# Mamba output products of the first half inside the recurrence, those of the second half inside the next attention

### Which function is being tuned?

```python
    for k in range(d_conv):
        conv = conv + xp[:, k:k + l, :] * conv_w[:, k]
    u = silu(conv)
    ...
    h = dA_t * h + dBu_t                     # over 256 steps in time, 512 channels x 16 states
    y = jnp.einsum('bds,bs->bd', h, C_t)
    ...
    y = jnp.moveaxis(ys, 0, 1) + u * D
    y = y * silu(z)
    return y @ W_out.T                       # 1024 x 512 times 512 x 256

    qk = jnp.einsum('bdm,bdn->bmn', qh, kh) * scale      # next block: 8 heads per batch entry
    sm = jax.nn.softmax(qk, axis=-1)
    ret = jnp.einsum('bmn,bcn->bcm', sm, vh)

x = _layernorm(x + _L0_attn_ref(x, ...), axis=-1)
x = _layernorm(x + _L0_xattn_ref(x, ctx_2048, ctx_2048), axis=-1)
x = _layernorm(x + _L0_ffn_ref(x, L0_ffn_W1, L0_ffn_W2, L0_ffn_W3), axis=-1)
```

### Which lines change?

The output products of tiles 0 to 3 (`OUT_AT`) are made in the last quarter of the recurrence, each in two halves in two neighbouring steps, in bank 7, every four steps; VectorE adds each to X and takes its statistics one step later (`add_half`). The transposes of quarter 2 (`yt` 2) leave steps 5 and 7 of that quarter and run after the loop. Behind the last gate VectorE makes the root and norm of tiles 0 to 3 alone. In the attention TensorE starts with the scores of units 0 and 1, then the last transposes of y and output tiles 4 and 5; tiles 6 and 7 follow in unit 1. VectorE adds them before unit 0 and in unit 1, GpSimd makes their root, and VectorE norms them in unit 3. The probabilities' buffer moves behind the Mamba weights, which are in use longer. Two counts of semaphores that come later are raised by 4 to match (left out below with a call in GpSimd's list of programs).

```diff
@@ -167,9 +167,11 @@
           (1, 11): ("ut", 2, 0), (1, 13): ("ut", 2, 1), (1, 15): ("z", 4),
           (2, 1): ("z", 5), (2, 3): ("z", 6), (2, 5): ("z", 7), (2, 7): ("yt", 0, 0), (2, 9): ("yt", 0, 1),
           (2, 11): ("ut", 3, 0), (2, 13): ("ut", 3, 1), (2, 15): ("yt", 1, 0),
-          (3, 1): ("yt", 1, 1), (3, 5): ("yt", 2, 0), (3, 7): ("yt", 2, 1)}
+          (3, 1): ("yt", 1, 1)}
+
+OUT_AT = {(3, 2 + 4 * i + half): (i, half) for i in range(4) for half in range(2)}
 PLACE = {what: n for n, what in enumerate([("bt", 0), ("ut", 0, 0), ("ut", 0, 1)] + list(BESIDE.values())
-                                       + [("yt", 3, 0), ("yt", 3, 1)])}
+                                       + [("yt", k, j) for k in (2, 3) for j in range(2)])}
 
 
 def quarter(buffer, k):
@@ -307,7 +309,7 @@
         sel = mb["sel3"]
 
 
-        c2 = Region(c_start)
+        c2 = Region(mb_start + pack_words("mamba"))
         PR = view(c2.take(2 * 8 * L)).rearrange("p (i j m n) -> p i j m n", i=2, j=4, m=2)
         PT = view(c2.take(2 * 2 * L)).rearrange("p (i n m) -> p i n m", i=2, n=2)
 
@@ -652,6 +654,8 @@
                     b = 7
                     if what != ("yt", 3, 1):
                         pe.wait_ge(S["side_copied"], PLACE[what])
+                    if what == ("yt", 2, 0):
+                        pe.wait_ge(S["x_added"], 4)
                     if what[0] == "bt":
                         if what[1] == 0:
                             pe.wait_ge(S["bc_copied"], 1)
@@ -688,6 +692,13 @@
                         mm = project_z(7, what[1])
                     mm.then_inc(S["side_ps"], 1)
 
+                def output(i, b, at=0, blocks=range(NBLK)):
+                    for m in blocks:
+                        mm = pe.matmul(psum[:, b, at:at + D], YS[:, m, i * P:(i + 1) * P], w_outT[:, m, :],
+                                       start=(m == 0), stop=(m == NBLK - 1))
+                    if m == NBLK - 1:
+                        mm.then_inc(S["out_ps"], 1)
+
                 pe.wait_ge(ld["ident"], 16)
                 pe.wait_ge(S["xs_copied"], 8)
                 beside(("bt", 0))
@@ -704,23 +715,36 @@
                         turn_term(it)
                     if at in BESIDE:
                         beside(BESIDE[at])
+                    if at in OUT_AT:
+                        i, half = OUT_AT[at]
+                        if half == 0:
+                            pe.wait_ge(S["side_copied"], PLACE["yt", 1, 1] + 1)
+                            if i > 0:
+                                pe.wait_ge(S["x_added"], i)
+                        output(i, 7, 0, (2 * half, 2 * half + 1))
                     if it >= 3:
                         sum_y(it - 3)
                 for it in range(STEPS - 3, STEPS):
                     sum_y(it)
-                beside(("yt", 3, 0))
-                beside(("yt", 3, 1))
-
-                pe.wait_ge(S["side_copied"], len(PLACE))
-                for i in range(NT):
-                    if i >= 2:
-                        pe.wait_ge(S["x_added"], i - 1)
-                    for m in range(NBLK):
-                        mm = pe.matmul(psum[:, 4 + i % 2, 0:D], YS[:, m, i * P:(i + 1) * P], w_outT[:, m, :],
-                                       start=(m == 0), stop=(m == NBLK - 1))
-                    mm.then_inc(S["out_ps"], 1)
-
-            def cross1():
+
+                beside(("yt", 2, 0))
+                beside(("yt", 2, 1))
+
+                def second_half(part):
+                    if part == 0:
+                        beside(("yt", 3, 0))
+                        beside(("yt", 3, 1))
+                        pe.wait_ge(S["side_copied"], len(PLACE))
+                        output(4, 6)
+                        output(5, 7)
+                    else:
+                        pe.wait_ge(S["x_added"], 6)
+                        output(6, 7)
+                        output(7, 7, D)
+
+                return second_half
+
+            def cross1(second_half):
                 pe.wait_ge(ld["ctx"], 16)
 
 
@@ -762,10 +786,16 @@
 
                 scores(0)
                 scores(1)
-                pe.wait_ge(S["x_added"], NT)
+                second_half(0)
                 for u in range(2 * NT):
                     turn_p(u, 0)
                     turn_p(u, 1)
+                    if u == 0:
+                        pe.wait_ge(S["x_added"], 5)
+                    if u == 1:
+                        second_half(1)
+                    if u == 2:
+                        pe.wait_ge(S["x_added"], NT)
                     if u + 2 < 2 * NT:
                         scores(u + 2)
                     weigh(u, 0)
@@ -1177,7 +1207,8 @@
                         down(j - 1)
                 down(TILES - 1)
 
-            for program in (mamba, cross1, swiglu, ttt, cross2, experts):
+            cross1(mamba())
+            for program in (swiglu, ttt, cross2, experts):
                 program()
 
 
@@ -1348,8 +1379,9 @@
                         silu_z(1)
                     if it > 0 and divmod(it - 1, NS) in BESIDE:
                         beside(BESIDE[divmod(it - 1, NS)])
-                beside(("yt", 3, 0))
-                beside(("yt", 3, 1))
+                for k in (2, 3):
+                    beside(("yt", k, 0))
+                    beside(("yt", k, 1))
 
             def cross1():
                 def exps(u, odd):
@@ -1763,6 +1795,14 @@
                                       ALU.mult)\
                        .then_inc(S["y_ready"], 1)
 
+                def add_half(i):
+                    if i == 0:
+                        dve.wait_ge(ld["x"], 16)
+                    dve.wait_ge(S["out_ps"], i + 1)
+                    dve.tensor_tensor(X[:, i, :], X[:, i, :], psum[:, 7, 0:D], ALU.add).then_inc(S["x_added"], 1)
+                    dve.wait_ge(S["x_added"], i + 1)
+                    step(dve.bn_stats(stats[:, i, :], X[:, i, :]))
+
                 input_term(0)
                 for it in range(STEPS):
                     k, st = it // NS, it % NS
@@ -1782,11 +1822,17 @@
                         gate_y(k - 1)
                     if k < 3 and st == 8 + (k == 1):
                         softplus_sum(k + 1)
+                    if OUT_AT.get((k, st - 1), (0, 0))[1] == 1:
+                        add_half(OUT_AT[k, st - 1][0])
+                add_half(3)
                 gate_y(3)
-                dve.wait_ge(ld["x"], 16)
-
-                add_norm(1, lambda i: psum[:, 4 + i % 2, 0:D], leave_last=True,
-                         groups=((0, 4), (4, 8)))
+                settle()
+                for i in range(NT // 2):
+                    step(dve.bn_aggr(mv[:, i, :], stats[:, i, :]))
+                settle()
+                inverse_root(rstd[:, 0:4], mv[:, 0:4, 1], 1.0, LN_EPS).then_inc(S["ln_rstd"], 4)
+                for i in range(NT // 2):
+                    apply_norm(1, i)
 
             def cross1():
                 def columns(u, odd):
@@ -1824,11 +1870,30 @@
 
                 bias(0)
                 normalise(0)
-                apply_norm(1, NT - 1)
+
+                def add_late(i):
+                    dve.wait_ge(S["out_ps"], NT if i >= 6 else i + 1)
+                    at = D if i == 7 else 0
+                    dve.tensor_tensor(X[:, i, :], X[:, i, :], psum[:, 6 if i == 4 else 7, at:at + D], ALU.add)\
+                       .then_inc(S["x_added"], 1)
+                    dve.wait_ge(S["x_added"], i + 1)
+                    step(dve.bn_stats(stats[:, i, :], X[:, i, :]))
+
+                add_late(4)
+                add_late(5)
                 for u in range(2 * NT):
                     if u + 1 < 2 * NT:
                         bias(u + 1)
                         normalise(u + 1)
+                    if u == 1:
+                        add_late(6)
+                        add_late(7)
+                        settle()
+                        for i in range(NT // 2, NT):
+                            dve.bn_aggr(mv[:, i, :], stats[:, i, :]).then_inc(S["ln_var"], 1)
+                    if u == 3:
+                        for i in range(NT // 2, NT):
+                            apply_norm(1, i)
                     if u % 2 == 0 and u >= 2:
                         add(u // 2 - 1)
                     if u % 2 == 1 and u >= 3:
...
@@ -2260,7 +2325,7 @@
 
             def rstd_tile(k, i):
 
-                pool.wait_ge(S["ln_var"], {2: 0, 5: NT}[k] + i + 1)
+                pool.wait_ge(S["ln_var"], {2: 4, 5: NT + 4}[k] + i + 1)
                 inverse_root(rstd[:, i:i + 1], mv[:, i, 1:2], 1.0, LN_EPS).then_inc(S["ln_rstd"], 1)
 
             def mamba():
@@ -2306,6 +2371,11 @@
                                        H[:, it % 3, :].rearrange("p (m t) -> p m t", m=2),
                                        CB[:, it % 4, :].unsqueeze(1).broadcast_to([P, 2, HALF]), ALU.mult)\
                         .then_inc(S["hc_ready"], 1)
+
+            def cross1():
+                late = slice(NT // 2, NT)
```

(2 more changed lines are left out.)

### What did one profiled run look like?

One profiled execution on the slowest core, in us unless ns is written; L12 is line 12 of the kernel. 1 busy time (PEld: TensorE's weight loads), 2 busy tenths in 40 slices (PEclk: granted clock), 3 DMA queues, 4 the chain that ended last, 5 costly groups with the idle time before them and its releaser, 6 DMA issues.

```text
span 1170.3 us, 14644 instructions
## 1 busy us (share of the span) xinstructions
PE 1010.0 (86%) x4522; PEld 665.3 (57%) x4522; DVE 743.4 (64%) x1708; ACT 626.3 (54%) x1595; POOL 527.4 (45%) x734
## 2 busy tenths in 40 slices
PE   7889867887788899988899999989998999988890
PEld 2446555776444346754456666666666656664780
DVE  3679889894788221788477557755775566535334
ACT  6768878991454411244576546754675466510341
POOL 3988798882035661022425142534253423125352
PEclk9769889898887999998999999999999999998895
DMA  3142322330990000100000000000000000004983
GB/s 114 39 135 78 115 72 63 95 99 33 344 285 27 1 1 0 34 1 1 1 1 1 1 1 1 1 1 1 1 1 1 1 1 1 1 1 140 304 259 108
DMA packets 36764, 69.10 MB, mean 59 GB/s; under 512 B 3848, under 2 KB 21260, under 8 KB 35920
## 3 DMA queue, kind: packets, MB, share of 16 engines
q1 hardware_dynamic: 33856, 63.43, 17.2%
q0 software_dynamic: 2256, 4.21, 1.0%
q10 hardware_dynamic: 576, 0.52, 0.1%
HBM read 58.69 MB, written 17.72 MB: 65 GB/s over the span
## 4 chain that ended last, share of the span: by engine, by line
PE 37%; DVE 18%; POOL 7%; issue 7%; ACT 6%; DMA 4%; SPq 0%; POOLq 0%; ACTq 0%; DVEq 0%
PE psum L1067 6%; PE psum L1043 5%; PE psum L969 5%; PE psum L795 5%; PE psum L935 5%; DMA rows_to<-arena 3%; DVE arena L1982 2%; PE psum L1056 2%; ACT arena L1363 2%; PE psum L803 2%; DVE arena L1993 2%; POOL arena L2305 2%; DVE arena L1817 2%; POOL rows_of L2398 1%; DVE arena L1984 1%
## 5 line engine op out<-in xcount | busy, mean ns | idle before, releaser
L2305 POOL TENSOR_TENSOR arena<-arena 128x1024 f32<-128x1024 f32 x64 | 154.9, 2443 | 31.6 <-PE psum L628 20.5
L2349 POOL TENSOR_TENSOR arena<-arena 128x512 f32<-128x512 f32 x48 | 53.5, 1115 | 235.6 <-DVE arena L1961 235.0
L1067 PE MATMUL psum<-arena 128*128 128x256 f32 x512 | 122.2, 380 | 5.7 <-ACT arena L1555 5.7
L1043 PE MATMUL psum<-arena 128*128 128x512 f32 x256 | 120.8, 594 | 5.2 <-ACT arena L1497 3.0
L1067 PEld LDWEIGHTS psum<-arena 128*128 128x128 f32 x512 | 96.4, 189 | 45.0 <-issue 26.9
L1982 DVE TENSOR_REDUCE arena<-psum 128x1 f32<-128x512 f32 x128 | 87.8, 686 | 52.3 <-PE psum L1043 52.1
L1555 ACT ACTIVATE arena<-psum 128x512 f32<-128x512 f32 x128 | 74.1, 598 | 65.5 <-PE psum L1056 63.8
L1778 DVE TENSOR_TENSOR_SCAN arena<-arena,psum 128x1024 f32<-128x1024 f32 x39 | 88.2, 2276 | 22.8 <-PE psum L648 17.9
L1539 ACT ACTIVATE arena<-psum,arena 128x512 f32<-128x512 f32 x128 | 98.4, 780 | 0.0
L1056 PE MATMUL psum<-arena 128*128 128x128 f32 x512 | 75.4, 278 | 13.4 <-DVE arena L1993 7.8
L1955 DVE TENSOR_TENSOR arena<-arena 128x512 f32<-128x512 f32 x48 | 33.2, 692 | 73.7 <-issue 28.6
(11 more groups left out here) (291 smaller groups left out, 2181.0 us busy)
## 6 DMA issues: line engine op xcount, KB each, us to landing
arena<-bc_rows SPq DMA_DIRECT2D x64, 256.0 KB, 3.1
arena<-experts_of SPq DMA_DIRECT2D x31, 384.0 KB, 4.1
experts_of<-in_moe SPq DMA_DIRECT2D x3, 2048.0 KB, 22.2
arena<-in_attn SPq DMA_DIRECT2D x1, 5408.0 KB, 25.4
rows_of<-arena SPq DMA_DIRECT2D x1, 3983.5 KB, 42.1
arena<-in_ffn SPq DMA_DIRECT2D x1, 3136.0 KB, 10.2
arena<-in_in SPq DMA_DIRECT2D x4, 512.0 KB, 5.3
arena<-in_ctx SPq DMA_DIRECT2D x1, 2048.0 KB, 9.7
```

What stands on the lines that cost most here:

```text
L1043: mm = pe.matmul(bank(2 * (h % 2) + m), QTR[:, h, m * P:(m + 1) * P], KTR[:, h // 4, :], start=True, stop=True)
L1067: mm = pe.matmul(psum[:, 6, 0:L], v[:, (h // 4) * HD:(h // 4 + 1) * HD], PT5[:, kt, :], start=(kt == 0), stop=(kt == KT - 1))
L2305: pool.tensor_tensor(HC[:, it % 3, :].rearrange("p (m t) -> p m t", m=2), H[:, it % 3, :].rearrange("p (m t) -> p m t", m=2), CB[:, it % 4 ...
```

### What were the times without the change?

| | |
|---|---|
| median of 3 runs | 1172.6 us (1172.44 to 1175.31) |
| the profiled execution, its own time | 1172.24 us |
| its span in the trace | 1170.3 us |
| mean granted TensorE clock | 0.936 |
| TensorE (PE) busy | 1010.0 us, 86% |
| VectorE (DVE) busy | 743.4 us, 64% |
| ScalarE (ACT) busy | 626.3 us, 54% |
| GpSimd (POOL) busy | 527.4 us, 45% |
| VectorE scans, `tensor_tensor_scan` (L1778), 64 | 145.4 us, 2.3 each |
| GpSimd products with C (L2305), 64 | 154.9 us, 2.44 each |

### What was predicted before the run?

VectorE was taken to set the pace in the recurrence's last quarter, with a serial 29.0 us behind the last gate. The terms -18.5 + 3 + 5.5 gave -10 us, gain shaded slightly: 1163 us, range 1158 to 1168.5.

### Faster or slower?

Change in run time: -0.71%.

The kernel became faster, by less than forecast. With the change the median is 1167.01 us (1162.70 to 1170.98, 9 runs), before it on the same chip 1175.31 us (1171.64 to 1182.03, 9 runs); the ratio is 0.9929, 95% interval 0.9906 to 0.9951. A second measurement of the two unchanged kernels, with new traces, gave 0.9926 (0.9891 to 0.9962). The forecast was 1163 us.

What follows compares the result with a forecast made beforehand.

Steps and rivals of the forecast that it cites:

- The saving behind the gate: From the last gate to the first turned probabilities: 10.5 us instead of 29.0, so 18.5 us saved.
- The root and first norm: Behind the last gate: four tiles need only aggregates, root and first norm, 3.1 us.
- the scores: Between the first norm and the first turned probabilities: attention scores, estimated at 2 us.
- the two output tiles: Before the first turned probabilities: two output tiles on TensorE, 3.75 us.
- the transposes with their copies: Before the first turned probabilities: the last transposes and their copies, 1.7 us.
- The cost in the recurrence: In the last quarter: adds with statistics on VectorE and stalls from TensorE's output tiles, taken as 3 us.
- TensorE's extra products would only add some stalls: In the recurrence: four output tiles, 1.87 us each, add some stalls, partly paid by two transposes and copies that leave.
- The adds on a full VectorE: In the recurrence: an add (0.42 us) and its statistics (about as much), three times on the full VectorE, 2.5 us.
- The cost in the attention: In the attention loop: two output tiles (perhaps 2 us show), two adds with statistics and aggregates, four norms: 5.5 us.
- The gain was to reach the end: Behind the attention: everything later hangs on its end, so the 10 us gain should reach the kernel's end.
- The forecast's way to a slower kernel: Recurrence pays 1 us a step for its last 14 steps, attention loop 8 us: about 1176 us; slower had chance 0.03.

Runs made afterwards that it cites:

- The first part alone: Against the kernel before: tiles 0 to 3 made inside the recurrence, tiles 4 to 7 after it, all before the attention; ratio 0.9944 (0.9920 to 0.9967).
- the second part alone: Against the kernel before: recurrence unchanged, tiles 0 to 3 right after it, tiles 4 to 7 inside the attention; ratio 0.9934 (0.9908 to 0.9960).

### Why was the prediction right in direction and too large in size?

The time of 1167.01 us lies inside the range of 1158 to 1168.5 us that was given, 4 us above the 1163 forecast, and the kernel was faster as forecast. The gain was forecast as 10 us and measured as 8.3. Of the 4 us, 2.7 are no fault of the mechanism: the forecast started from 1172.6 us for the kernel before, which came out at 1175.31 in this measurement.

The main cause of the gain was named rightly. Between the last gate of the Mamba recurrence and the first turned probabilities of the attention stood the output products of all eight tiles, two roots, the norms and a softmax, one after another. The kernel is faster because half of that work left this stretch, which fell from 30.24 us to 14.73 and 14.80 us in two traces; what the change puts elsewhere costs. With the new traces of both kernels the sum is -15.4 for this stretch, +5.2 between the first and the last scan of the last quarter, +3.5 in the attention, and -1.6 in small differences, together -8.3 us at the end of the attention, and the span was 8.0 us shorter (1162.9 after 1170.9).

That the size came so near is in part luck. Against the forecast the saving was 3.1 us smaller and the recurrence cost 2.2 us more, while the attention cost 2.0 us less, and 1.6 us came from the small differences, for which the forecast had no term. Of these, 0.5 us lie before the last quarter's first scan, a part that the change does not touch, and 1.0 us between the last scan and the last gate, a stretch in which the two traces of the kernel before differ by 0.9 us themselves.

- **The saving behind the gate was forecast as 18.5 us and was 15.4.** From the end of the gate's 1.24 us on, 10.5 us had been forecast, and 13.6 were measured. The root and first norm (3.1 forecast, 280.04 less 276.81 is 3.2) and the scores (2 and 2.1) were right. Mis-sized were the two output tiles, forecast at 3.75 us by two tiles at full clock, and 5.83 us long; and the transposes with their copies, 1.7 forecast and 2.6 measured (284.73 less 282.15). TensorE waited 2.71 us for the first norm, after little work since the gate, and the granted clock was 0.63 from 283 to 291 us. With the products of tiles 0 to 3 made right behind the recurrence instead, so that TensorE was at work until 277 us, the clock was back at 1.00 when the same two output tiles came, and they took 3.75 us. The kernel before had shown it too: behind its last gate the first four tiles took 9.00 us, more than twice the 3.75 us of the two tiles that the forecast took as its price. In the Trainium skill's "TensorE: Matmul & The Clock Gate", section "Part 1: The HAM clock gate", the throttled 1.2 GHz is the default and activity releases 2.4 GHz, and the number of slow matmuls of one kernel differs from run to run. The traces agree with the first by the clocks just given, and with the second: from the first turned probabilities to the add of tile 6 the granted clock was 0.86 in one execution of the change and 1.00 in another.
- **The cost in the recurrence was forecast as 3 us and was 5.2 (6.25 in the other trace).** The step that failed is that TensorE's extra products would only add some stalls, partly paid by the two transposes that leave. They did not: 3.1 to 3.2 us came from one place. The first product stands one step behind a transpose in the same PSUM bank, with the sum for the next gate queued behind it. TensorE waited for ScalarE's copy, 2.52 us in one trace and 1.05 us in the other, and then the product ran ahead of the sum, 1.13 us in the one and 2.08 us, at the lower clock, in the other. With the product one step later, behind the sum, the stretch took 12.99 us instead of 16.13 to 16.42, and 13.03 to 13.06 in the kernel before. How much the wait costs without the product, and the product without the wait, no run shows.
- **The adds on a full VectorE were forecast at 2.5 us.** The later scans lost 2.1 to 3.0 us, so the size is right, but the adds are only a part of the reason. With the three adds left out (and the products kept) 1.4 us of the loss stayed, as two waits of 0.70 us for the terms that TensorE turns.
- **The cost in the attention was forecast as 5.5 us** and was 5.3 us in one trace and 3.5 us in the other. The difference between the traces is 1.6 us before tile 6 is added, where the granted clock was 0.86 once and 1.00 the other time. Which part of the forecast's 5.5 us, products, adds or norms, was too large, no run shows.
- **The gain was to reach the end, and did.** The attention ended 8.3 us earlier, and the span was 8.0 us shorter. The forecast's way to a slower kernel, 1 us a step in the recurrence, did not come.
- **What the forecast did not see** is that the two parts of the change overlap. With only tiles 4 to 7 inside the attention and the others behind the recurrence the ratio was 0.9934 (0.9908 to 0.9960), with both parts 0.9929 and 0.9926. The first part alone gave 0.9944 (0.9920 to 0.9967). By the traces, products inside the recurrence save 4.3 us behind the gate and lose 7.1 us before it, set against a trace in which scans 0 to 4 took 11.2 us and not the 13 us of the kernel before. A difference between the second part alone and both parts is not shown by the times.

Open is the spread behind the attention: over eight traces of kernels with the same code there, from the third block's first product to the end, 779.5 to 784.4 us were measured, and nothing here says why.

### What carries over to other kernels?

Work moved into a loop is free only if no engine is near full there; ask for every engine that takes it, and for the shared bank, when its last user will have let go of it and what stands behind the new work in the same queue. When two parts of a change shorten the same stretch, forecast each alone and both together. Price at the lower clock the matmuls that follow a stretch in which TensorE had little to do: the two output tiles priced at 3.75 us took 5.48 to 6.18 us in the four traces with tiles 0 to 3 in the recurrence and tiles 4 to 7 in the attention.

### What did the runs show that I had not expected?

A half product that stands one step early cost more than its own time. Its four matmuls take 1.03 us at full clock, and the stretch became 3.1 to 3.2 us longer. In one trace TensorE waited 2.52 us for the copy ahead of it, and VectorE then waited 2.18 us at the gate and 2.73 us at the next scan, as the delay went on from queue to queue; in the other the three waits were 1.05, 2.38 and 0.91 us. The second surprise is how far one trace can stand from the median: the first trace of the change showed 3.6 us of gain at the end of the attention, the second 8.3 us, with the same code. Four traces of kernels with the product in step 2 show 16.13 to 16.42 us for scans 0 to 4, while the same stretch without it took 13.03 and 13.06 us in the kernel before and 11.16 us in the second part alone, where TensorE's granted clock stayed at 1.00.
